# Self-attention with one row tile of TensorE for each head, and score maxima taken two banks at a time

### What does this kernel compute?

```python
q, k, v = ...                                    # (B=2, h=16, T=512, dh=8)
scores = jnp.einsum('bhqd,bhkd->bhqk', q, k) * SCALE
scores = scores - jnp.max(scores, axis=-1, keepdims=True)
attn = jnp.exp(scores)
attn = attn / jnp.maximum(jnp.sum(attn, axis=-1, keepdims=True), 1e-12)
ctx = jnp.einsum('bhqk,bhkd->bhqd', attn, v)
```

### Which lines change?

Each head now has a row tile of 32 rows: its 8 features times four, where the rows are q_hi, q_lo, q_hi and one for the maxima, against k_hi, k_hi, k_lo and 1.0. DMAs put the parts there with a stride of four partitions; the keys of all four groups stay in KS and nothing is built for a head. A matmul for a head contracts over 32 rows. Steps of scores and maxima alternate one to one, with the maxima 20 steps ahead and in other row tiles than the scores beside them. Maxima lie in two pairs of banks, and one DVE instruction reduces a pair; the transposed scores have two banks. The maxima are spread to their rows by the transposes, and DVE adds them to the queries. The marker rows are gone, and three memsets on POOL come into the projection stage.

```diff
-        units = [(b, g) for g in range(4) for b in range(B)]
-        MX_BANKS = [0, 1, 2]
-        ST_BANKS = [3, 4, 5]
-        LEAD = 4
+        units = [(b, g) for b in range(B) for g in range(4)]
+        ST_BANKS, PVB, MISC = (4, 5), 6, 7
+        LEAD = NG + 4
+        TURN, JOIN = 13, 14
...
+        def row_group(j):
+            return slice(32 * j, 32 * j + 32)
+
+        def max_tile(n):
+            u, i = divmod(n, NG)
+            q, j = divmod(i, NJ)
+            return u, q, (j + 2) % NJ
+
+        def max_bank(n):
+            return 2 * (n // 2 % 2) + n % 2
...
+                    for c, name in enumerate(Q_STACK):
+                        sp.dma_start(q_base(u)[c:P:4, :].bitcast(F32),
+                                     parts[name][32 * g:32 * g + 32, tokens(u)].bitcast(F32)
+                                     ).then_inc(*q_loaded[u % 2].up(16))
...
-                    for j in range(1, 4):
-                        pool.tensor_scalar(KS[0:96, s, j, :], k_base(g)[0:96, tok], K("stack")[0:96, j:j + 1],
-                                           None, ALU.mult).then_inc(*built.up())
...
+                    if n % 2 == 0 and n >= 4:
+                        pe.wait_ge(*mx_used.at(n // 2 - 1))
+                    r, n_keys = row_group(j), (q + 1) * P if causal else S
+                    ins = pe.matmul(bank[:, max_bank(n), 0:n_keys], q_base(u)[r, q * P:(q + 1) * P],
+                                    keys(u)[r, 0:n_keys], start=True, stop=True)
...
-                    ins = pe.matmul(st[:, lo:S], key_op(u, j)[:, kt * P:(kt + 1) * P], query_op(u, j)[:, lo:S],
-                                    start=True, stop=True)
+                    ins = pe.matmul(st[:, lo:S], keys(u)[r, kt * P:(kt + 1) * P], q_full(u)[r, lo:S], start=True,
+                                    stop=True)
...
                     for n in range(NG):
                         scores(u, n)
-                        if n % NJ == 1 and u * QT + n // NJ >= 1:
+                        if u * NG + n + LEAD < NU * NG:
+                            max_step(u * NG + n + LEAD)
+                        if n % NJ == VALUES and u * QT + n // NJ >= 1:
                             values(*divmod(u * QT + n // NJ - 1, QT))
-                        if u + 1 < NU:
-                            for i in maxima_of(n):
-                                max_step(u + 1, i)
...
+                    dve.tensor_reduce(neg_max[:, u % 2, q, j:j + 2], bank[:, first:first + 2, 0:n_keys], X_AXIS, ALU.max,
+                                      negate=True).then_inc(*mx_used.up())
...
+                def join_maxima(u):
+                    dve.wait_ge(*mt_done.at(u + 1))
+                    if u >= 2:
+                        dve.wait_ge(*st_done.at((u - 1) * NG))
+                    dve.tensor_tensor(q_full(u), q_base(u).bitcast(F32), bank[:, MISC, :], ALU.add
+                                      ).then_inc(*q_joined.up())
...
-                def maxima_rows(u):
-                    act.wait_ge(*mt_done.at(u + 1))
-                    act.copy(QM[96:104, u % 2, :], bank[0:8, MISC, :]).then_inc(*m_ready.up())
-
-                def build_first(u):
...
-                    act.copy(QM[0:96, s, :], q_base(g)[0:96, tok]).then_inc(*first_built.up())
-                    act.activation(KS[0:96, s, 0, :], k_base(g)[0:96, tok], ACT.Copy, scale=K("stack")[0:96, 0:1]
-                                   ).then_inc(*first_built.up())
...
# the projection stage
+            @block.gpsimd
+            def _(pool):
+                pool.memset(x_lo[:, :].bitcast(F32), 0.0)
+                pool.memset(max_cols, 0.0)
+                pool.memset(KS[:, :, :, :].bitcast(F32), 1.0)
...
# the first block, and the stage of ternary weights
-            dve.wait_ge(*init_done.at(1))
-            marked_rows(dve)
...
-                dve.wait_ge(*v_clear.at(1))
-                constant_rows(dve)
+                gate_spread(dve)
```

More of the change, by code:

```diff
@@ L64 @@
 CONSTS = [
-    ("ident", 128), ("rot", 128), ("headmask", 16), ("sel", 16), ("marks", 4), ("stack", 4), ("causal_s", 128),
+    ("ident", 128), ("rot", 128), ("headmask", 16), ("sel", 16), ("causal_s", 128),
     ("causal_st", 128), ("l1_cos", 512), ("l1_sin", 512), ("l2_cos", 512), ("l2_sin", 512), ("l3_cos", 1),
@@ L106, in shape_constants @@
     put("sel", (row == np.arange(16)) | (row == 32 + np.arange(16)))
-    put("marks", (row == 96 + np.arange(4)) | (row == 100 + np.arange(4)))
-    put("stack", (row % 32 // DH == np.arange(4)) & (row < 96))
     token = np.arange(P)
@@ L229, in build @@
     probs = sb("probs", [P, 2, 4, HF])
-    neg_max = sb("neg_max", [P, QT, 4])
-    max_parts = sb("max_parts", [P, QT, 8], F32R)
+    neg_max = sb("neg_max", [P, 2, QT, 4])
     max_wide = sb("max_wide", [P, QT, 66])
@@ L261, in build @@
     x_keep = att_feat[:, 7, :].rearrange("p (t d) -> p t d", d=D)
-    zeros = o_sums
+    max_cols = o_sums[:, :].rearrange("p (q c) -> p q c", q=QT)
     lg = sb("lg", [P, NT, 24])
@@ L279, in steps, with gate_spread @@
         return step
[L281 to L286, removed]
-        marked_rows(dve)
-        gate_spread(dve)
-    def gate_spread(dve):
+    def gate_spread(eng):
         for e in range(16):
-            dve.tensor_scalar(sel[:, e, :], zeros[:, 0:P], K("sel")[:, e:e + 1], None, ALU.add)
+            eng.tensor_scalar(sel[:, e, :], ones128, K("sel")[:, e:e + 1], None, ALU.mult)
     with nc.Block() as block:
-        t_done, init_done = signals("t_done"), signals("init_done")
+        t_done = signals("t_done")
         @block.sync
@@ L509, in norm_stage, with project_stage @@
         signals.settle()
-    def project_stage(source, wq, wk, wv, bq, bk, bv, cos=None, sin=None, restore=False):
+    def project_stage(source, wq, wk, wv, bq, bk, bv, cos=None, sin=None):
         proj, raw, v_done, rotated, rot_used, hi_done = (
@@ L871, in split_maxima @@
                     hi, lo = max_wide[:, :, 0:65:64], max_wide[:, :, 1:66:64]
-                    step(dve.tensor_copy(hi.bitcast(F32R), neg_max[:, :, 0:2]))
-                    dve.tensor_tensor(lo.bitcast(F32R), neg_max[:, :, 0:2], hi, ALU.subtract
+                    step(dve.tensor_copy(hi.bitcast(F32R), neg_max[:, 0, :, 0:2]))
+                    dve.tensor_tensor(lo.bitcast(F32R), neg_max[:, 0, :, 0:2], hi, ALU.subtract
                                       ).then_inc(*mp_done.up())
@@ L1016, in flush_of @@
-        def flush_of(u):
-            return units[u][1] == 3
+        ST_BANKS, PVB, MISC = (4, 5), 6, 7
+        NS = len(ST_BANKS)
+        LEAD = NG + 4
+        TURN, JOIN = 13, 14
+        VALUES, COPY, RESULT, FLUSH = 2, 3, 6, 9
+        Q_STACK, K_STACK = ("q_hi", "q_lo", "q_hi"), ("k_hi", "k_hi", "k_lo")
+        (mx_done, mx_used, mp_done, mt_done, q_joined, st_done, exp_done, pv_done, o_ready, ot_done, on_done,
+         fl_done, fl_used) = (signals(n) for n in (
+             "mx_done", "mx_used", "mp_done", "mt_done", "q_joined", "st_done", "exp_done", "pv_done", "o_ready",
+             "ot_done", "on_done", "fl_done", "fl_used"))
@@ new lines, in attention_stage, with tokens, q_base, q_full @@
+        q_loaded = [signals(f"q_loaded{i}") for i in range(2)]
+        k_loaded = [signals(f"k_loaded{g}") for g in range(4)]
+        step_sig = signals("dve_step")
+        def tokens(u):
+            return slice(units[u][0] * S, units[u][0] * S + S)
+        def q_base(u):
+            return x_lo[:, (u % 2) * HF:(u % 2 + 1) * HF]
+        def q_full(u):
+            return QM[:, u % 2, :]
+        def keys_of(g):
+            return KS[:, g // 2, 2 * (g % 2):2 * (g % 2) + 2, :].rearrange("p a n -> p (a n)")
@@ L1019, in attention_stage, with keys @@
+        def keys(u):
+            return keys_of(units[u][1])[:, tokens(u)]
+        def row_group(j):
[6 more added lines that the diff above has]
+            return 2 * (n // 2 % 2) + n % 2
         with nc.Block() as block:
@@ L1021, in _, with load_queries @@
             def _(sp):
[L1022 to L1035, removed]
-                    if u >= 2:
-                        pool.wait_ge(*st_done.at((u - 1) * NG))
-                    for j in range(1, 4):
-                        pool.tensor_scalar(KS[0:96, s, j, :], k_base(g)[0:96, tok], K("stack")[0:96, j:j + 1],
-                                           None, ALU.mult).then_inc(*built.up())
+                def load_queries(u):
+                    g = units[u][1]
+                    if u >= 2:
+                        sp.wait_ge(*q_joined.at(u - 1))
+                    for c, name in enumerate(Q_STACK):
+                        sp.dma_start(q_base(u)[c:P:4, :].bitcast(F32),
+                                     parts[name][32 * g:32 * g + 32, tokens(u)].bitcast(F32)
+                                     ).then_inc(*q_loaded[u % 2].up(16))
@@ new lines, in load_keys @@
+                def load_keys(g):
+                    for c, name in enumerate(K_STACK):
```

(140 more changed lines are left out.)

44 lines of the change are left out of this document (5 added, 39 removed).

### What did one profiled run look like?

The page is one execution under the profiler, slowest core; times in us unless marked ns, Lnnn a source line. Parts: engine busy times, 40 slices in busy tenths (PEclk is TensorE's granted clock), DMA queues, the critical chain, the costliest instruction groups (busy, mean ns, idle before and its releaser), DMA issues. The chain is left out here.

```text
span 1932.0 us, 20771 instructions
## 1 busy us (share of the span) xinstructions
PE 1533.5 (79%) x6779; PEld 981.2 (51%) x6779; DVE 1240.5 (64%) x2558; ACT 909.6 (47%) x1617; POOL 541.3 (28%) x410
## 2 busy tenths in 40 slices
PE   3887599986988888887954997978696967699767
PEld 2443477762444444456842554766474755344433
DVE  4664699983677777745555554746676967666344
ACT  2665477772333333332322563435565756266422
POOL 2221233310233333322222231314243422422110
PEclk8899599995999999997756897968887978699769
DMA  6000111101222232200012000002010100200000
GB/s 199 17 1 1 66 35 43 34 1 39 60 67 67 67 72 67 67 20 4 1 44 49 17 1 7 1 4 73 11 44 12 33 1 1 66 1 1 1 1 11
DMA packets 28560, 63.09 MB, mean 33 GB/s; under 512 B 6667, under 2 KB 9125, under 8 KB 27941
## 3 DMA queue, kind: packets, MB, share of 16 engines
q1 hardware_dynamic: 28021, 60.59, 11.6%
q10 hardware_dynamic: 432, 1.18, 0.3%
HBM read 26.62 MB, written 0.52 MB: 14 GB/s over the span
## 5 line engine op out<-in xcount | busy, mean ns | idle before, releaser
L1153 DVE TENSOR_REDUCE neg_max<-bank 128x1 f32<-128x512 f32 (+3 forms) x384 | 215.5, 617 | 142.7 <-PE bank L1056 89.8
L1217 ACT ACTIVATE probs<-bank 128x512 f32<-128x512 f32 (+3 forms) x384 | 192.4, 544 | 116.4 <-PE bank L1087 76.0
L1730 PE MATMUL bank<-operands,KS 128*128 128x512 f32 x768 | 224.5, 402 | 12.7 <-DVE operands L1770 12.6
L1770 DVE TENSOR_TENSOR operands<-att_feat,operands 128x512 fp32r<-128x512 f32 x256 | 223.8, 874 | 0.4
L1780 DVE TENSOR_TENSOR att_feat<-att_feat,bank 128x512 f32<-128x512 f32 x256 | 175.3, 685 | 50.5 <-ACT att_feat L1754 40.6
L1713 PE MATMUL bank<-QM,KS 128*128 128x512 f32 x512 | 206.6, 407 | 0.0
L1056 PE MATMUL bank<-KS,QM 96*128 96x512 f32 (+3 forms) x384 | 161.9, 472 | 43.4 <-ACT KS L1207 36.4
L1039 POOL TENSOR_SCALAR KS<-att_feat,consts 96x512 fp32r<-96x512 f32 x72 | 111.3, 1560 | 295.8 <-PE bank L1087 152.1
L1730 PEld LDWEIGHTS bank<-operands,KS 128*128 128x128 f32 x768 | 140.4, 188 | 57.7 <-DVE operands L1770 29.0
L1087 PE MATMUL bank<-QM,KS 128*128 128x512 f32 (+3 forms) x384 | 148.0, 419 | 24.3 <-ACT QM L1198 22.1
L1742 ACT CAST operands<-att_feat 128x512 fp32r<-128x512 f32 x256 | 156.8, 612 | 9.4 <-DVE att_feat L1780 9.4
(11 more groups left out here) (299 smaller groups left out, 2878.5 us busy)
## 6 DMA issues: line engine op xcount, KB each, us to landing
probs<-in_experts SPq DMA_DIRECT2D x32, 512.0 KB, 3.4
KS<-operands SPq DMA_DIRECT2D x96, 128.0 KB, 2.4
att_feat<-operands SPq DMA_DIRECT2D x63, 128.0 KB, 2.9
sel<-operands SPq DMA_DIRECT2D x48, 128.0 KB, 2.4
QM<-operands SPq DMA_DIRECT2D x24, 128.0 KB, 2.4
gate_parts<-operands SPq DMA_DIRECT2D x24, 128.0 KB, 2.4
weights<-in_weights SPq DMA_DIRECT2D x1, 2560.0 KB, 16.4
weights<-in_weights SPq DMA_DIRECT2D x1, 1992.0 KB, 8.1
```

The costliest lines, as they stand in the source:

```text
L1153: ins = dve.tensor_reduce(o, bank[:, MX_BANKS[n % NX], 0:keys], X_AXIS, ALU.max, negate=True)
L1217: act.activation(probs[:, kt % 2, j, lo:S], bank[:, ST_BANKS[m % NS], lo:S], ACT.Exp, scale=scale).then_inc(*exp_done.up())
L1730: ins = pe.matmul(bank[:, 6 + hf, :], weight_part(n, w)[:, fs], h_part[:, m % 4, x, :].bitcast(F32R), start=False, stop=(n == first + expe ...
L1770: dve.tensor_tensor(h_part[:, i % 4, 1, :].bitcast(F32R), h_buf[:, i % 3, :], h_part[:, i % 4, 0, :], ALU.subtract).then_inc(*lo_ok.up())
```

### What were the times without the change?

| what | value |
|---|---|
| median of 3 runs | 1942.28 us (1933.68 to 1947.76) |
| the profiled execution, span | 1932.0 us |
| busy, whole span | PE 1533.5, DVE 1240.5, ACT 909.6, POOL 541.3 us |
| first attention stage, one unit | 16.1 us |
| second (causal), one unit | 13.9 us |
| third, one unit | 15.9 us |
| busy in 94 to 113 us (19 us, first stage) | PE 16.69, DVE 13.63, ACT 12.60, POOL 4.64 us; granted clock 1.00 |
| granted clock in 40 to 56 us (the first unit's maxima) | 0.50 |

### Did it help?

Slower: a run takes 10.1% more time than it did.

The changed kernel takes 2134.82 us (median of 4 runs, 2130.09 to 2142.38), the kernel before 1940.74 us in the same sessions: a ratio of 1.1005, 95% interval 1.0971 to 1.1038. It is 194 us slower. The profiled execution has a span of 2129.7 us, 197.7 us more than before.

A forecast was written before the change was run, and what follows sets the result against it. No single engine was taken to bound the kernel, but waits between DVE, ACT and PE. Gains of 40, 7 and 5 us less 3 us given back sum to -49 us: 1893 us predicted, range 1852 to 1948 us.

The forecast's parts named there:

- The half clock: Attention units: a quarter of the rows in use halves the clock, unit about 18 us, kernel near 1975 us; slower chance 0.12.
- The precedent that it named: Attention units: the granted clock could fall to half as it did while the first maxima ran, 0.50.
- The masked stage: Attention stage with masks: 32 full-height mask matmuls a unit break overlap on PE; gain still 1 us a unit, 7 us.
- the broken overlap: Masked stage, PE: 32 full-height mask matmuls in a unit stop matmuls in different row tiles from overlapping.
- The gain of the schedule: Two stages without a mask: unit from 16.1 to likely 13.3 us, about 2.8 us less, 40 us over some 7.2 units each.
- a paired reduction: DVE in attention units: a joined reduction takes perhaps 1.15 us against 1.23 us for two, saving 0.7 us a unit.
- the join: DVE in attention units: the new join of queries and maxima costs about 0.7 us.
- the marker rows: On the path and at the start: removing them, 3.3 us of DVE once and less at the start, saves 5 us together.
- The loss of 1 us a stage from loading on one queue: Start of each attention stage: loading first operands on one queue instead of two gives back 1 us a stage, 3 us.

### Why was the prediction wrong?

**The outcome and its cause.** The kernel became 194 us slower (ratio 1.1005), and 1893 us had been predicted. The cause is the 32-row matmuls. With them TensorE's clock was at 1.2 GHz for most of the attention stages that ran at 2.4 GHz (granted 0.52 to 0.57 instead of 0.97 to 1.00), and in the masked stage each 128-row mask between them lets nothing run beside it and brings two changes of height. The masks' full height alone is half of the loss: with the masks over 32 rows the kernel took 2038.64 us, 96 us less. With the height put back to 128 rows and all else of the change kept, the clock was 1.00 and the kernel took 1934.87 us, 0.9949 (0.9911 to 0.9987) of the kernel before.

**The half clock was named, but as the unlikely side, and priced too low.** The prediction gave a slower kernel a chance of 0.12: with a quarter of the rows in use the clock would halve, a unit would take 18 us instead of 16.1 and the kernel 1975 us. That is what happened to the clock, but 20.5 and 20.3 us were measured in the stages without a mask. Row tiles did overlap, four matmuls starting within 0.01 us, but this did not make up for it: with two score banks the turn is matmul, exponential, matmul, and the matmul's 0.79 us and the values' 1.94 us (0.39 and 1.06 us before) stand in that chain. Issuing each score and maximum twice brought the clock back to 1.00, and a unit fell from 20.5 to 16.9 us.

**PE's busy share did not tell the clock.** The prediction gave no ground for holding the half clock unlikely. The precedent that it named, 0.50 while the first maxima ran, was a stretch of 96-row matmuls, so it said nothing of rows. Nor would a busy PE have been a ground: with all heads in one row tile, without overlap, PE was busy 109.8 of 110 us and the granted clock was 0.52; with 128 rows it was busy 102.7 of 110 us and the clock was 1.00. The Trainium skill, "TensorE: Matmul & The Clock Gate", Part 1, puts the clock down to how busy PE has been recently. By that rule alone the kernel with one row tile should have run at the full clock; the measurement decides, and here the rows in use counted too.

**The masked stage was the step that failed most.** The prediction said that the 32 full-height mask matmuls of a unit break the overlap on PE, and still gave the stage a gain of 1 us a unit. It lost 16.7 us a unit (13.9 to 30.6 us), 117 us in all. Running the masks over the 32 rows of the head's tile, same number and columns, brought a unit down to 17.2 us: 13.4 of the 16.7 us are the masks' full height, 0.42 us a mask. The remaining 3.3 us are left to the low clock and the schedule. So the broken overlap was named but given no price, and the changes of height were not in the sum at all. The Trainium skill, "TensorEngine Tiling (Array Packing)", Key Properties, says that changing the tiling mode drains TensorE. The trace agrees that a change costs time: at the full clock a mask came 0.42 us after a 512-column 32-row matmul and the next matmul 0.16 us after the mask, where in the kernel before, without a change of height, it was 0.32 and 0.04 us. That is 0.22 us a mask, by estimate about 7 of the 13.4 us; the rest would be lost overlap, and no run separates the two. The 13.4 us in some seven units are 94 us, twice the whole gain that was forecast.

**The gain of the schedule was not there either.** Expected were 2.8 us a unit from even alternation, ACT's lighter load, paired maxima and less waiting. With full height and the full clock a unit went from 16.2 to 15.9 us, and a masked one from 13.9 to 14.4 us; what 32-row matmuls without added work would take at the full clock was not measured. The prediction also put DVE, ACT and PE at 12 to 13 us of work in a unit each, while the busy times from 94 to 113 us make 11.5, 10.7 and 14.1 us of it (PE with its overlaps). ACT did lose its extra work and was busy 65.4 of 110 us instead of 72.8, but a unit got only 0.2 us shorter. DVE gained nothing: a paired reduction takes 1.22 us, two single ones took 1.23 us, where 1.15 us had been assumed, and the join took 0.68 us, as assumed. What ACT saved turned into waits: between two blocks of four steps it stood idle for PE, while PE first waited for DVE's pair and then worked on the values, here with full height:

```profile
94.82 2.35 DVE L1126 TENSOR_REDUCE neg_max<-bank 128x2 f32<-128x1024 f32 x2
...
96.09 0.49 PE L1034 MATMUL bank<-KS,x_lo 128*128 128x512 f32 x1
...
96.51 1.06 PE L1075 MATMUL bank<-probs,v_aug 128*32 128x512 f32 x8
...
97.51 0.50 PE L1061 MATMUL bank<-QM,KS 128*128 128x512 f32 x1
...
98.04 1.79 ACT L1185 ACTIVATE probs<-bank 128x512 f32<-128x512 f32 x3 [1.42 <-PE bank L1061]
```

The maximum at 96.09 us starts when the first of two paired reductions ends (94.82 + 1.22 = 96.04 us). The values follow it, the next score only at 97.51 us, and ACT has then been idle 1.42 us.

**The small terms.** For the marker rows, which are gone, 5 us were expected. The first norm ended 0.8 us earlier, and the stretch of the ternary weights was 4.8 us shorter, of which the marker rows were 3.3 us; the sum held, in part by luck. The loss of 1 us a stage from loading on one queue did not come in the first stage: its first maximum started at 39.9 us instead of 42.0 us.

**Open.** Which measure of work the clock follows is not settled beyond this: the same number of matmuls of the same columns, not overlapping, kept it at full with 128 rows and not with 32. A cross-attention stretch that the diff does not touch took 102 us instead of 116 us, with a clock of 0.75 instead of 0.68. This is no effect of the change: the same stretch took 115 us in the changed kernel with full height and with doubled maxima, 113 us without the mask matmuls, and 102 us with one row tile. Why it varies is open.

### What carries over to other kernels?

A matmul over a quarter of the rows is not a free saving: before cutting the height of the matmuls that keep TensorE occupied, ask whether the granted clock survives it, for at half the clock the other matmuls of the stage pay too (here a block of values, 1.06 to 1.94 us). Be wary of mixing tile heights in a fine-grained sequence: here each full-height mask between 32-row matmuls cost 0.42 us, while a unit with the same masks at the tile's height took 17.2 us and one without masks 17.6 us. And an engine that is freed (ACT here) gives time only where it ended the waits; look for the turn of banks and waits that does.

### What did the runs show of the hardware that was not expected?

- PE busy 109.8 of 110 us with 32-row matmuls at a granted clock of 0.52, against 1.00 with 128-row matmuls at 102.7 of 110 us.
- Issuing each 32-row score and maximum twice brought the clock to 1.00 and shortened a unit from 20.5 to 16.9 us; doubling only the maxima left it at 0.54, and a unit took 24.0 us.
- A 128-row mask matmul among 32-row matmuls cost 0.42 us against one of 32 rows, at the low clock and with the lost overlap in it. At the full clock the two changes of height around a mask alone added 0.22 us (0.42 and 0.16 us from start to start, against 0.32 and 0.04 us).
- A reduction over two banks, 1024 columns, took 1.22 us, and two over one bank, 0.62 us each back to back, 1.23 us: joining them saved next to nothing.
